# Attention's sums of squares over heads: positions on the column groups, and roots spread by mask products

**Trace summary.** How to read it: one execution, slowest core, us unless ns; L and a number is a source line. 1 busy time by engine, 2 the same in 40 slices (tenths; PEclk the granted TensorE clock), 3 DMA queues, 4 the chain that set the end, 5 groups by cost and what they waited for, 6 DMA issues and landing times.

```text
span 252.6 us, 4360 instructions
## 1 busy us (share of the span) xinstructions
PE 218.9 (87%) x1327; PEld 149.0 (59%) x1327; DVE 200.3 (79%) x567; ACT 124.5 (49%) x192; POOL 128.4 (51%) x145
## 2 busy tenths in 40 slices
PE   4959299999992689999999999999869899999940
PEld 1514199999991244334334345447535699999930
DVE  3958558999997685998999989997667479999840
ACT  2500144445340374999999989734400445454200
POOL 8372677345554001176998988204003777355460
PEclk9997779999998589999999999999967999999995
DMA  6799833201111500000000000001540333111110
GB/s 174 209 367 376 310 106 103 66 21 36 42 34 43 166 0 3 0 0 0 0 0 3 0 0 0 3 3 48 149 137 12 97 101 106 38 37 34 43 41 3
DMA packets 19350, 18.38 MB, mean 73 GB/s; under 512 B 2944, under 2 KB 16512, under 8 KB 19200
## 3 DMA queue, kind: packets, MB, share of 16 engines
q1 hardware_dynamic: 16768, 11.80, 15.0%
q0 software_dynamic: 2560, 6.30, 8.1%
HBM read 11.80 MB, written 6.29 MB: 72 GB/s over the span
## 4 chain that ended last, share of the span: by engine, by line
PE 67%; SPq 7%; DMA 7%; DVE 6%; issue 5%; POOL 2%; ACT 2%; POOLq 0%; DVEq 0%; ACTq 0%
PE p_a L868 9%; PE p_b L868 8%; PE p_y L877 7%; PE p_m L877 6%; PE p_y L985 6%; PE p_x L985 5%; PE p_b L924 5%; PE p_b L794 5%; DMA rows<-pairs,tok_i 3%; PE p_a L917 3%; SPq L362 3%; POOL out_x L446 2%; SPq L348 2%; PE p_c L937 2%; DMA pairs<-xr 2%
## 5 line engine op out<-in xcount | busy, mean ns | idle before, releaser
L614 ACT COPY w_now<-w_sb 128x644 f32 x46 | 33.4, 731 | 25.1 <-DVE rows L1241 12.6
L440 POOL DMA_INDIRECT rows<-pairs,tok_i x32 | 32.5, 1014 | 16.9 <-issue 9.1
L794 PE MATMUL p_b<-ones_b 128*128 128x512 bf16 x101 | 31.8, 482 | 10.4 <-DMA xr<-x_rows 6.6
L1232 DVE TENSOR_SCALAR hT<-p_a,w_now 128x128 f32<-128x128 f32 x96 | 27.0, 344 | 11.0 <-PE p_a L868 10.4
L794 PEld LDWEIGHTS p_b<-ones_b 128*128 128x128 bf16 x101 | 11.6, 120 | 26.5 <-issue 14.1
L868 PE MATMUL p_a<-imb,w_now 128*128 x192 | 26.9, 284 | 0.1
L877 PE MATMUL p_y<-w_sb,hT 128*128 x192 | 25.6, 277 | 0.9 <-DVE hT L1232 0.9
L1232 DVE TENSOR_SCALAR hT<-p_b,w_now 128x128 f32<-128x128 f32 x88 | 24.8, 344 | 1.2 <-PE p_b L868 0.6
L868 PEld LDWEIGHTS p_a<-imb,w_now 128*128 128x128 f32 x192 | 24.1, 197 | 1.0 <-issue 0.6
L446 POOL DMA_INDIRECT x_rows<-rows,tok_i x16 | 15.8, 984 | 17.5 <-DVE rows L1249 17.2
L868 PE MATMUL p_b<-imb,w_now 128*128 x176 | 24.2, 282 | 0.0
(11 more groups left out here) (250 smaller groups left out, 410.4 us busy)
## 6 DMA issues: line engine op xcount, KB each, us to landing
w_sb<-in_w SPq DMA_DIRECT2D x2, 2048.0 KB, 8.9
pairs<-xn SPq DMA_DIRECT2D x8, 256.0 KB, 4.0
pairs<-xr SPq DMA_DIRECT2D x8, 256.0 KB, 4.3
xr<-in_x SPq DMA_DIRECT2D x4, 256.0 KB, 3.5
xr<-x_rows SPq DMA_DIRECT2D x4, 256.0 KB, 3.7
cw_sb<-in_conv_w SPq DMA_DIRECT2D x1, 512.0 KB, 4.4
w_sb<-in_b SPq DMA_DIRECT2D x1, 512.0 KB, 9.1
rows<-pairs,tok_i POOLq DMA_INDIRECT x32, 2.8
```

Source lines behind the costliest of these rows:

```text
L440: g_.indirect_dma_start(out=rows[:, b, :, :].rearrange("p i d -> p (i d)"), out_offset=None, in_=pairs[:, :], in_offset=bass.IndirectOffse ...
L614: nc.scalar.copy(w1_now[:, i % 3, :], w1_sb[:, bass.ds(e, 1), :].rearrange("p a h -> p (a h)")).then_inc(w1_ready, 1)
L794: mm(p_b[:, :], ones_b[:, :], ones, start=True, stop=True)
L1232: last = ts(hT[:, i % 2, P * j:P * (j + 1)], p_h[i % 2][:, P * j:P * (j + 1)], w1_now[:, i % 3, HID + j:HID + j + 1], 0.0, ALU.add, ALU.max)
```

**Timings so far.**

| what | value |
|---|---|
| median of 3 runs | 252.94 us (252.74 to 254.66) |
| the profiled execution | 254.35 us, its span 252.6 us |
| TensorE busy | 218.9 us, 87% of the span |
| VectorE busy | 200.3 us, 79% |
| GpSimd busy | 128.4 us, 51% |
| ScalarE busy | 124.5 us, 49% |
| chain that ended last | PE 67%, SPq 7%, DMA 7%, DVE 6%, issue 5% |

**Reference program.**

```python
num_re, num_im, den = jnp.split(jnp.cumsum(merged, axis=1), 3, axis=-1)
inv_den = 1.0 / jnp.maximum(den, jnp.float32(0.0001))
re = (num_re * inv_den).reshape(b, l, K, H * M)
im = (num_im * inv_den).reshape(b, l, K, H * M)
mean_sq = (jnp.sum(jnp.square(re), -1) + jnp.sum(jnp.square(im), -1)) / (2.0 * H * M)
rs = jax.lax.rsqrt(mean_sq[..., None] + 1e-05)
y = re * rs * norm_scale[:H * M] @ W_re + im * rs * norm_scale[H * M:] @ W_im
y = y.reshape(b, l, D)
return y * x_gate @ out_proj_w
```

**Patch.** In a group of 512 positions, the four column groups of the array now take the four quarters n of the positions, 128 each, and every column group adds all eight planes of its quarter in PSUM; nothing is left to fold, and `SUMS` keeps heads of quarter n on partitions 32n to 32n+31. The reciprocal and the root stay at 128x128 and the root is not repeated. Four masks `spread_sb[:, n, :]`, each 1 where a row of quarter n belongs to the channel's head, spread it to channels by a product with the root as the moving side. GpSimd builds the four masks in place of `fold` and `expand`.

```diff
-            steps.did(g_.memset(fold[:, :], 0.0))
-            steps.did(g_.memset(expand[:, :], 1.0))
+            steps.did(g_.memset(spread_sb[:, :, :], 0.0))
             steps.did(g_.memset(earlier[:, :], 0.0))
...
-            for c in range(NG):
-                steps.then(g_.affine_select(out=fold[:, :], in_=fold[:, :], compare_op=ALU.not_equal, fill=1.0, base=-K * c,
-                                            pattern=[[-1, K]], channel_multiplier=1))
...
-                e = expand[K * c:K * (c + 1), :]
+                e = spread_sb[K * c:K * (c + 1), c, :]
+                steps.then(g_.memset(e, 1.0))
                 steps.then(g_.affine_select(out=e, in_=e, compare_op=ALU.is_ge, fill=0.0, base=0, pattern=[[1, P]], channel_multiplier=-H))
                 steps.then(g_.affine_select(out=e, in_=e, compare_op=ALU.is_ge, fill=0.0, base=H - 1, pattern=[[-1, P]], channel_multiplier=H))
...
-            def expand_rs(c):
+            def head_roots(c):
 
                 act.wait_ge(root_ready, c + 1)
-                nc.scalar.activation(rs_of(c).rearrange("p n k h -> p (n k) h"),
-                                     sums_inv[:, c, :].rearrange("p (m a) -> p m a", a=1).broadcast_to([P, P, H]),
-                                     ACT.Sqrt, scale=1.0 / S_DIV).then_inc(rs_ready, 1)
+                nc.scalar.activation(root_of(c), inverse_of(c), ACT.Sqrt, scale=1.0 / S_DIV).then_inc(rs_ready, 1)
 
...
-            def folded_squares(c):
-
-                act.wait_ge(parts_done, c + 1)
-                if c >= 1:
-                    act.wait_ge(sq_done, c)
-                nc.scalar.copy(parts[:, :], p_m[:, :]).then_inc(parts_ready, 1)
 
...
             root_table()
-            expand_rs(0)
-            expand_rs(1)
+            head_roots(0)
+            head_roots(1)
             imag_squares(2)
-            folded_squares(2)
             real_squares(3)
             imag_squares(3, M // 2)
-            expand_rs(2)
-            folded_squares(3)
+            head_roots(2)
             group_roots(0, slice(0, 2 * GT))
-            expand_rs(3)
+            head_roots(3)
...
-                mm(p_c[:, :], expand[rows_c, :], pw[rows_c, :], start=True, stop=True).then_inc(pwp_done, 1)
+                mm(p_c[:, :], spread_sb[rows_c, c, :], pw[rows_c, :], start=True, stop=True).then_inc(pwp_done, 1)
 
...
                 pe.wait_ge(den2_ready, 1)
                 pe.wait_ge(sq_ready, 2 * c + 1)
                 for j in range(M):
-                    mm(p_m[K * j:K * (j + 1), :], head_mask[:, :], sq[:, j, :], start=True, stop=False)
+                    for n in range(GT):
+                        mm(SUMS[K * n:K * (n + 1), :], head_mask[:, :], sq[:, j, P * n:P * (n + 1)], start=(j == 0), stop=False)
                 rows_c = slice(K * c, K * (c + 1))
+                for n in range(GT):
+                    mm(SUMS[K * n:K * (n + 1), :], ident[rows_c, rows_c], den[rows_c, P * n:P * (n + 1)], start=False, stop=False)
+
+            def imag_parts(c):
+                pe.wait_ge(sq_ready, 2 * c + 2)
                 for j in range(M):
-                    mm(p_m[K * j:K * (j + 1), P * j:P * (j + 1)], ident[rows_c, rows_c], den[rows_c, P * j:P * (j + 1)], start=False, stop=False)
-
-            def imag_parts(c):
-                pe.wait_ge(sq_ready, 2 * c + 2 + (c == NG - 1))
-                for j in range(M):
-                    last = mm(p_m[K * j:K * (j + 1), :], head_mask[:, :], sq[:, M + j, :], start=False, stop=True)
+                    if c == NG - 1 and j == M // 2:
+                        pe.wait_ge(sq_ready, 2 * NG + 1)
+                    for n in range(GT):
+                        last = mm(SUMS[K * n:K * (n + 1), :], head_mask[:, :], sq[:, M + j, P * n:P * (n + 1)],
+                                  start=False, stop=(j == M - 1))
                 last.then_inc(parts_done, 1)
-
-            def square_sums(c):
-                pe.wait_ge(parts_ready, c + 1)
-                for n in range(GT):
-                    last = mm(SUMS[:, K * n:K * (n + 1)], parts[:, P * n:P * (n + 1)], fold[:, :], start=True, stop=True)
-                last.then_inc(sq_done, 1)
 
...
-                    last = spread(p_rs[c % 2][:, P * n:P * (n + 1)], rs_of(c)[:, n, :, :])
+                    last = mm(p_rs[c % 2][:, P * n:P * (n + 1)], spread_sb[:, n, :], root_of(c), start=True, stop=True)
...
-                dve.wait_ge(sq_done, c + 1)
-                v.reciprocal(sums_inv[:, c, :], SUMS).then_inc(root_ready, 1)
+                dve.wait_ge(parts_done, c + 1)
+                v.reciprocal(inverse_of(c), SUMS).then_inc(root_ready, 1)
 
```

More of the change, by code:

```diff
@@ L115, in build @@
         head_mask = sb("head_mask", [P, K])
-        fold = sb("fold", [P, K])
         since = sb("since", [P, P], BF16)
@@ L126, in build @@
         round_c = sb("round_c", [P, 1])
-        expand = sb("expand", [P, P])
+        spread_sb = sb("spread_sb", [P, NG, P])
         tw = sb("tw", [P, CH])
@@ L180, in build @@
         sq = sb("sq", [P, 2 * M, CH])
-        sums_inv = sb("sums_inv", [P, NG, P])
-        parts = rows[:, 6:8, :, :].rearrange("p r i d -> p (r i d)")
-        rs_of = lambda c: rows[:, 2 * c:2 * c + 2, :, :].rearrange("p r i (k h) -> p (r i) k h", h=H)
+        inverse_of = lambda c: rows[:, 2 * c, 0, :]
+        root_of = lambda c: rows[:, 2 * c, 1, :]
         ln1 = sb("ln1", [P, 5])
@@ L275, in build @@
         parts_done = sem("parts_done")
-        parts_ready = sem("parts_ready")
         r_ready = sem("r_ready")
@@ L294, in build @@
         w_real = sem("w_real")
-        sq_done = sem("sq_done")
         root_ready = sem("root_ready")
@@ L750, in _ @@
             round_planes(2, (2, 3))
-            folded_squares(0)
             cosine(2, 0)
@@ L759, in _ @@
             round_planes(3, (2, 3))
-            folded_squares(1)
             cosine(3, 0)
@@ L926, in project_gates @@
                     last.then_inc(zg_done, 1)
-            def spread(dst, src):
-                return nc.tensor.transpose(dst, src.rearrange("p k h -> p (k h)"), ident[:, :])
             def weights(c):
@@ L1060, in _ @@
             project_gates(2)
-            square_sums(0)
             weights(3)
@@ L1068, in _ @@
             project_gates(3)
-            square_sums(1)
             imag_heads(2)
@@ L1076, in _ @@
             real_heads(3, (2, 3))
-            square_sums(2)
             imag_heads(3, (0, 1))
@@ L1083, in _ @@
             imag_heads(3, (2,))
-            square_sums(3)
             imag_heads(3, (3,))
```

**After the run.** Run time went down by 0.69%.

| | before | changed |
|---|---|---|
| median, 20 runs each | 254.94 us | 252.91 us |
| ratio, 95% interval | | 0.9931 [0.9911, 0.9951] |
| the profiled execution, its span | 254.35 us, 252.6 us | 253.73 us, 252.0 us |
| TensorE busy | 218.9 us | 217.8 us |
| ScalarE busy | 124.5 us | 121.2 us |

The ratio is 1.7 us (1.2 to 2.3) of 252.94 us, the median that the forecast started from; the quotient of the two medians of 20 runs, 0.992, lies inside its interval. The two spans differ by only 0.6 us because of what lies ahead of the change: the first product of L937's kind (L913 after), with which the attention stage starts here, begins at 104.46 us before and at 105.40 us after; over seven traces of this study it began between 103.17 and 106.03 us (the latest in an execution of the slower state, which the ratios leave out; the stage ran at granted clock 1.00 in it too).

The account below looks back on a forecast made before the run. TensorE was taken as the bound, VectorE close behind; 3.24 us of folds less 1.76 of spreads saves 1.5 us, of which 1.0 reaches the end: 252.94 - 1.0 = 251.9 us, range 250.6 to 254.2.

Parts of the forecast that it names:

- The fold: TensorE, once in each of four groups: its eight records advance TensorE by 0.81 us, 3.24 us in all, which goes.
- the sums keep their price: Mask sums on TensorE: 64 records of 128 columns per group for 16 of 512, still 1.0 us a half.
- paid once at a change of shape: L954 row on TensorE: 0.35 us against 0.22 streamed; the 0.13 us comes once, not per round.
- The way to slower: Mask sums: poorly overlapping 128-column rounds cost 1.4 us a half, 3.2 us more over eight; 255.9 us; slower had chance 0.13.
- the spread is dearer: Root spread on TensorE: four full f32 products for four transposes, 0.89 us for 0.45, 1.76 us more in all.
- part of the early gain is waited away: Before 165 us: VectorE is full up to there, so part of TensorE's gain is lost to waiting; no size given.
- ScalarE's copy of the partial sums: It goes too; in the last group it stands between the sums and the reciprocal; no separate size given.
- the cap at the end: Last group: VectorE's earlier work ends at 170.75 us, so the reciprocal can come earlier by 0.85 us and hardly more.
- the shorter root: Last group: a root of 128 columns, not 512, gives some 0.2 us, as an estimate.
- The forecast's own sum of TensorE time: TensorE over all four groups: folds removed less dearer spreads, 3.24 - 1.76 = 1.5 us saved, not all reaching the end.

**Why the prediction was right, and which step of it missed.**

The forecast was 251.9 us, 1.0 us less, most likely within 1%; measured was a ratio of 0.9931 [0.9911, 0.9951], 1.7 us (1.2 to 2.3) less. The direction, the class and the range held; the gain was mis-sized, below the interval. The numbers below are of the attention stage, from its first product with the weights (group 0) to the start of VectorE's third residual add, which fell from 70.62 to 68.93 us, at full granted clock both times.

**Main cause.** The fold took TensorE's time in a stretch where TensorE bounds, 0.81 us for each of four groups. Put back in the changed kernel as bare products that nothing waited for, it cost 1.13 us in groups 0 and 1 and 1.79 us in groups 2 and 3. The dearer spreads of the roots take part of that back.

**Right: the sums keep their price.** The forecast left the mask sums at 1.0 us a half (the real or the imaginary planes of a group) although the records went from 8 of 512 columns to 32 of 128; they took 1.01. The 32x32 products between the two halves advance TensorE by 0.35 us, 0.13 more than their columns stream in, and the forecast read that as paid once at a change of shape: the row is 0.35 us after, and the 32 records show no such price per round. By the Trainium skill's "TensorEngine Tiling (Array Packing)", section "Tiling Modes", a change of the tiling mode drains the engine; the trace agrees as far as a price of 0.13 to 0.14 us comes once per row of a new shape. It stands in the 128x32 sums too: 1.00 us, where two rounds of 512 columns stream in 0.86, by the 3.43 us of eight such records in full products. No run isolated its cause. The way to slower, 1.4 us or more a half, did not come about.

**Right in size, overcounted at the end: the spread is dearer.** Four f32 products for four transposes were costed at 0.89 us for 0.45, 1.76 us in all; each took 0.89. With half of these products left out in all groups the stage fell by 0.80 us, all of it from the first two groups (0.85 us there). In the last two groups the dearer spreads did not cost their 0.88 us: before, two groups of transposes took 1.54 us with the 0.34 us that the last waited for its root; changed, two spreads took 1.83 without a wait, 0.29 more.

**Right, but incomplete: part of the early gain is waited away.** Of two folds, 1.62 us, 1.08 arrived. In the changed kernel TensorE waits about 0.57 us for VectorE's running sums ahead of the last group's real heads. What the forecast did not see is that ScalarE's copy of the partial sums had to go as well: in the changed kernel with the copy alone put back the stage took 69.84 us, with the fold's time alone in groups 0 and 1 it took 70.06, and with both there 70.06 again. TensorE's own order of work and the line ScalarE, GpSimd, VectorE's scans meet ahead of those heads, and the later one sets the start. The stretch up to the first spread took 53.28 us before, 53.33 with the fold's time put back and 53.11 with the copy, against 52.20 changed: removing only one of the two would have given at most 0.2 us there.

**Missed: the cap at the end.** The forecast said that in the last group the reciprocal can come earlier by its wait of 0.85 us "and hardly more", since VectorE's variance chain ended only then, and took 1.0 us as the whole gain. It came 2.06 us earlier, counted from the start of the stage. The variance chain was treated as fixed, but it starts with residual adds that wait for TensorE's output products: the first add began 62.04 us into the stage before and 60.92 after, 1.12 us earlier. That moved the chain, and the 0.85 us of waiting for the fold came on top, together 1.97 of the 2.06 us. With the fold's time back in groups 2 and 3, nothing waiting for it, the reciprocal moved back by 0.91 us of its own accord. And the reciprocal no longer ended last: changed, its root is ready at 171.73 us and the last spread starts at 172.19, with TensorE busy for all of the 16.73 us from the first spread on. So the shorter root (0.31 us for 0.63), on which the forecast put 0.2 us, was worth nothing there either. The copy, which the forecast named as standing between sums and reciprocal, was worth nothing in the last two groups: with it and its wait put back, the stretch from the first spread to the end of the stage was 16.73 us, as without.

**How the parts add up.** From start to start in the two traces, the stage lost 1.07 us up to the first spread and 1.73 us between the second spread and the third, where the other two folds stood; the first two spreads took 0.81 us more (1.88 for 1.07) and the last two 0.29 more. That leaves 1.70 us less, with 1.69 measured. The forecast's own sum of TensorE time, 3.24 less 1.76, is 1.5 us, but its nearness to 1.69 is partly luck: the folds gave 2.80 us and not 3.24, the spreads took back 1.10 and not 1.76.

**What to carry to other kernels.**

A wait at the end caps a gain only if the work that ended before it would not itself move: follow that work back to what released it, and if that is the engine which gets faster, add its shift to the wait. Where two engines' lines of work meet, taking time off one may give nothing until the other is shortened too, so a part's cost found by putting it back alone must not be added to another's. To tell effects of 1 us from runs that scatter by more, measure the stage from one fixed instruction to another.

**What the runs showed of the hardware.**

- Cutting four products of 512 columns, one on each of the four column groups of the array, into sixteen of 128, four on each, costs nothing: 32 records with their 32 loads of 128x32 advanced TensorE by 1.01 us, against 1.00 us for 8. The loads' busy time rose from 0.16 to 0.81 us and stayed hidden.
- Changing to 32x32 shapes and running eight records of 128 columns advances the engine by 0.35 us, where the columns alone are 0.22 us by the 0.11 us that such a record takes.
- ScalarE's Sqrt of 128x128 took 0.31 us and of 128x512 0.63 us.
